# Graph attention and quantised FFN on one core: the next tile's first norm placed after kmat on VectorE, y work gated on kmat, x1 in two slots

**Trace summary.** One profiled execution on the slowest core, in us unless ns is written; L12 is line 12 of the kernel. 1 busy time (PEld: TensorE's weight loads), 2 busy tenths in 40 slices (PEclk: granted clock), 3 DMA queues, 4 the chain that ended last, 5 costly groups with the idle time before them and its releaser, 6 DMA issues.

```text
span 813.4 us, 12386 instructions
## 1 busy us (share of the span) xinstructions
PE 731.3 (90%) x3928; PEld 596.2 (73%) x3928; DVE 692.5 (85%) x1857; ACT 340.1 (42%) x593; POOL 217.5 (27%) x194
## 2 busy tenths in 40 slices
PE   7999997979979797997979899797988979799973
PEld 6878886868768686886868678686867868687751
DVE  4899979798897979979797997979799797978897
ACT  4423442534434353443535444253444425344351
POOL 0011024060421506033050603305060230605115
PEclk9999999999999999999999999999999999999997
DMA  7210101111020110202011020111102011100102
GB/s 261 104 53 1 53 1 52 52 52 52 0 103 0 52 52 25 78 0 78 25 52 52 0 103 0 55 48 52 52 0 103 0 52 52 52 0 1 53 0 104
DMA packets 20081, 39.08 MB, mean 48 GB/s; under 512 B 992, under 2 KB 1120, under 8 KB 20064
## 3 DMA queue, kind: packets, MB, share of 16 engines
q1 hardware_dynamic: 20064, 38.87, 13.6%
HBM read 22.09 MB, written 16.78 MB: 48 GB/s over the span
## 4 chain that ended last, share of the span: by engine, by line
PE 54%; DVE 36%; issue 7%; ACT 1%; DVEq 1%; DMA 1%; SPq 0%; POOL 0%
PE ring L306 35%; PE gram L402 11%; DVE ae L824 7%; DVE st L691 4%; DVE hT_lo L679 3%; DVE y_lo L679 3%; DVE ae L840 2%; DVE ae L801 2%; DVE deg L831 2%; PE ring L437 2%; PE ring L333 2%; DVE coef L838 2%; DVE ae L818 1%; PE ring L354 1%; DVE kmat L842 1%
## 5 line engine op out<-in xcount | busy, mean ns | idle before, releaser
L529 ACT ACTIVATE y_hi<-ring 128x512 fp32r<-128x512 f32 x130 | 77.8, 600 | 162.3 <-PE ring L306 159.4
L306 PE MATMUL ring<-wvo_hi,hT_lo 128*128 128x512 f32 x256 | 101.9, 398 | 0.0
L306 PE MATMUL ring<-wvo_hi,hT_hi 128*128 128x512 f32 x256 | 100.9, 394 | 0.9 <-DVE y_lo L679 0.9
L306 PE MATMUL ring<-wvo_lo,hT_hi 128*128 128x512 f32 x256 | 101.1, 395 | 0.0
L1022 POOL TENSOR_TENSOR rstd<-ve,minus_half 128x4 f32<-128x4 f32 x16 | 16.2, 1012 | 313.3 <-DVE ve L697 313.3
L679 DVE TENSOR_TENSOR y_lo<-ring,y_hi 128x512 fp32r<-128x512 f32 x130 | 84.5, 682 | 7.9 <-ACT y_hi L529 7.7
L1041 POOL TENSOR_TENSOR rstd<-ve,minus_half 128x2 f32<-128x2 f32 x32 | 22.4, 701 | 222.2 <-DVE ve L697 222.2
L1032 POOL TENSOR_TENSOR y<-y,x 128x512 f32<-128x512 f32 x60 | 80.0, 1333 | 4.7
L1030 POOL TENSOR_TENSOR y<-y,rhs_scale 128x512 f32<-128x512 f32 x60 | 79.4, 1323 | 0.0
L402 PE MATMUL gram<-y_lo,hT_hi 128*128 128x256 f32 x256 | 72.3, 283 | 0.0
L402 PE MATMUL gram<-y_hi,hT_hi 128*128 128x256 f32 x256 | 72.3, 283 | 0.0
(11 more groups left out here) (150 smaller groups left out, 1779.4 us busy)
## 6 DMA issues: line engine op xcount, KB each, us to landing
xr<-in_x_dram SPq DMA_DIRECT2D x16, 1024.0 KB, 5.3
out_dram<-y SPq DMA_DIRECT2D x15, 1024.0 KB, 4.3
xr<-in_L_gnn_W_lang_dram SPq DMA_DIRECT2D x4, 256.0 KB, 5.6
y<-in_L_gnn_W_O_dram SPq DMA_DIRECT2D x1, 1024.0 KB, 8.1
xr<-in_L_gnn_W_grav_dram SPq DMA_DIRECT2D x1, 1024.0 KB, 10.3
x<-in_L_gnn_W_V_dram SPq DMA_DIRECT2D x1, 1024.0 KB, 13.7
y<-in_L_ffn_rhs_dram SPq DMA_DIRECT2D x1, 1024.0 KB, 8.3
out_dram<-xr SPq DMA_DIRECT2D x4, 256.0 KB, 2.1
```

The lines of the kernel that those rows point to most:

```text
L306: mm = nc.tensor.matmul(dst, lhs(a, k), rhs(b, k), start=(n == 0), stop=(n == last))
L529: return nc.scalar.activation(dst, src, ACT.Copy)
```

**Timings so far.**

| what | number |
|---|---|
| median of 3 runs | 814.73 us (814.16 to 816.69) |
| span of the profiled execution | 813.4 us |
| TensorE busy | 731.3 us (90%) |
| VectorE busy | 692.5 us (85%) |
| ScalarE busy | 340.1 us (42%) |
| GpSimd busy | 217.5 us (27%) |
| TensorE idle before the transposes of kmat (L437), all tiles | 58.3 us, released by VectorE's kmat (L842) |

**Reference program.**

```python
def layer1(h, adj):                      # h = layernorm(x)
    z_l, z_g, v = h @ W_lang.T, h @ W_grav.T, h @ W_V.T
    zn = z_l / norm(z_l)
    A_l = max(zn @ zn.T, 0) * not_eye
    A_g = exp(-d2(z_g) / (2 * sigma * sigma)) * not_eye
    K = w * row_stochastic(A_l * adj) + (1 - w) * row_stochastic(A_g * adj)
    return (K @ v) @ W_O.T

def layer2(h, rhs):                      # h = layernorm(x)
    q_lhs, lhs_scale = int8_rows(h)      # absmax / 127 of each row
    q_rhs, rhs_scale = int8_columns(rhs)
    return (q_lhs @ q_rhs) * lhs_scale * rhs_scale

x = x + layer1(layernorm(x), adj)
x = x + layer2(layernorm(x), L0_ffn_rhs)
```

**Change tried.** On VectorE the first-norm statistics of tile i+1 move from the head of step i to between and behind the two halves of `x1_rows`, and the rows h move from before and after the edge weights to between the second layer's rounding steps. On GpSimd `y_rows` starts only once kmat of the step's tile is done, and the factor of the first norm comes after those of the second. x1 gets two slots, by tile parity, so that the wait of `x1_rows` for the last tile's y falls away. The store of a tile becomes two stores of two graphs, each with its own semaphore, and `center` waits for the half it overwrites. A memset of one column goes in between x1 and its statistics.

```diff
         y_hi, y_lo = sb("y_hi", [P, C, G, 2, N], F32R), sb("y_lo", [P, C, G, 2, N], F32R)
         half_gram = sb("half_gram", [P, G, 2, N])
         v_hi, v_lo = sb("v_hi", [P, G, D], F32R), sb("v_lo", [P, G, D], F32R)
-        x1 = sb("x1", [P, G, D])
+        x1 = sb("x1", [P, 2, G, D])
         q = sb("q", [P, G, D], BF16)
         qT = sb("qT", [P, G, C, N], BF16)
         y = sb("y", [P, G, D])
 
-        def x1_of(t):
-            return h if isinstance(t, int) and t == LAST else x1
+        def x1_row(t, g):
+            return x1[:, bass.ds(t % 2, 1), g].rearrange("p a d -> p (a d)")
 
         def y_of(t, g):
             return xr[:, (LAST - 2) % XRING, g, :] if isinstance(t, int) and t == LAST else y[:, g, :]
...
             sp.dma_start(raw_rhs[:], ffn_rhs.rearrange("(c p) f -> p c f", p=P)).then_inc(rhs_loaded, 16)
 
             def store(t):
-                sp.wait_ge(y_ready, G * (t + 1))
-                sp.dma_start(out_rows[:, bass.ds(t, 1)].rearrange("p a g d -> p (a g) d"), y[:]).then_inc(stored, 16)
+                for half in range(2):
+                    s = slice(2 * half, 2 * half + 2)
+                    sp.wait_ge(y_ready, G * t + 2 * half + 2)
+                    sp.dma_start(out_rows[:, bass.ds(t, 1), s].rearrange("p a g d -> p (a g) d"), y[:, s]).then_inc(stored[half], 16)
 
             def load(t):
                 slot = t % XRING
...
                     sp.wait_ge(y_ready, G * LAST + g // 2 + 1)
                 else:
                     sp.wait_ge(last_y_ready, (g + 1) // 2)
-                sp.dma_start(out_rows[:, LAST, g], y_of(LAST, g)).then_inc(stored, 16)
-            sp.wait_ge(stored, 16 * (T - 1 + G))
+                sp.dma_start(out_rows[:, LAST, g], y_of(LAST, g)).then_inc(last_stored, 16)
+            for half in range(2):
+                sp.wait_ge(stored[half], 16 * (T - 1))
+            sp.wait_ge(last_stored, 16 * G)
 
 
         @block.tensor
...
 
             def center(t, half):
                 act.wait_ge(neg_mean_ready, 2 * t + half + 1)
-                if half == 0 and not (isinstance(t, int) and t in (0, LAST)):
-                    act.wait_ge(stored, 16 * t)
+                if not (isinstance(t, int) and t in (0, LAST)):
+                    act.wait_ge(stored[half], 16 * t)
                 for g in (2 * half, 2 * half + 1):
-                    nc.scalar.activation(cen_of(t, g), x1_of(t)[:, g, :], ACT.Identity, bias=neg_mean[:, g:g + 1]).then_inc(cen_ready, 1)
+                    nc.scalar.activation(cen_of(t, g), x1_row(t, g), ACT.Identity, bias=neg_mean[:, g:g + 1]).then_inc(cen_ready, 1)
 
             def q_round(t, half):
                 act.wait_ge(qmul_ready, 2 * t + half + 1)
...
 
             def x1_rows(t, half):
 
-                dst = x1_of(t)
+
                 for g in (2 * half, 2 * half + 1):
-                    if not (isinstance(t, int) and t in (0, LAST)):
-                        dve.wait_ge(y_ready, G * (t - 1) + g + 1)
                     dve.wait_ge(kv_done, G * t + g + 1)
-                    nc.vector.tensor_tensor(dst[:, g, :], bank("kv", g)[:], tile_x(t, g), ALU.add).then_inc(x1_ready, 1)
+                    nc.vector.tensor_tensor(x1_row(t, g), bank("kv", g)[:], tile_x(t, g), ALU.add).then_inc(x1_ready, 1)
                 dve.wait_ge(x1_ready, G * t + 2 * half + 2)
-                ln_stats(lambda g: dst[:, g, :], st2, mv2, ve2, (st2_ready, mv2_ready, ve2_ready), t, half)
+                nc.vector.memset(wait_slot[:], 0.0)
+                ln_stats(lambda g: x1_row(t, g), st2, mv2, ve2, (st2_ready, mv2_ready, ve2_ready), t, half)
                 dve.wait_ge(mv2_ready, G * t + 2 * half + 2)
                 s = slice(2 * half, 2 * half + 2)
                 nc.vector.tensor_scalar(neg_mean[:, s], mv2[:, s, 0], -1.0, None, ALU.mult).then_inc(neg_mean_ready, 1)
...
                 prev = not (isinstance(i, int) and i == 0)
                 t = i - 1
 
-                if not (isinstance(i, int) and i == 1):
+                if prev:
+                    norms(t)
+                else:
                     ln1_stats(i + 1, 0)
                     ln1_stats(i + 1, 1)
-                if prev:
-                    norms(t)
-                ln1_rows(i + 1, (0, 1))
+                    ln1_rows(i + 1, (0, 1))
                 y_lo_chunk(i, "yl", 0)
                 if prev:
                     language_edges(t)
...
                 y_lo_chunk(i, "yg", 1)
                 if prev:
                     kT_lo_part(t)
-                    ln1_rows(i + 1, (2, 3))
                     y_lo_chunk(i, "yg", 2)
                     y_lo_chunk(i, "yg", 3)
                     x1_rows(t, 0)
+                    ln1_stats(i + 1, 0)
                     x1_rows(t, 1)
+                    ln1_stats(i + 1, 1)
                     scales(t, 0)
                     v_lo_rows(i, 0)
                     scales(t, 1)
                     v_lo_rows(i, 1)
                     q_rows(t, 0)
+                    ln1_rows(i + 1, (0, 1))
                     v_lo_rows(i, 2)
                     q_rows(t, 1)
+                    ln1_rows(i + 1, (2, 3))
                     v_lo_rows(i, 3)
                     qT_rows(t, 0)
                 else:
...
                     rhs_chunk(2)
                     v_lo_rows(i, 3)
                     rhs_chunk(3)
-                    ln1_stats(2, 0)
-                    ln1_stats(2, 1)
                 for k in range(C - 1):
                     hT_lo_chunk(i + 1, k)
                 if prev:
...
 
             rstd1_rows(0)
 
-            def y_rows(t):
-
+            def y_rows(t, after):
+
+
+                pool.wait_ge(k_ready, after + 1)
                 for g in range(G):
                     pool.wait_ge(ffn_out, G * t + g + 1)
                     nc.gpsimd.tensor_tensor(y[:, g, :], y[:, g, :], rhs_scale[:], ALU.mult).then_inc(ffn_scaled, 1)
                     pool.wait_ge(ffn_scaled, G * t + g + 1)
-                    nc.gpsimd.tensor_tensor(y[:, g, :], y[:, g, :], x1[:, g, :], ALU.add).then_inc(y_ready, 1)
+                    nc.gpsimd.tensor_tensor(y[:, g, :], y[:, g, :], x1_row(t, g), ALU.add).then_inc(y_ready, 1)
 
             def inverse_norms(t):
                 pool.wait_ge(sqf_ready, t + 1)
...
 
             def body(i):
                 prev = not (isinstance(i, int) and i == 0)
-                rstd1_rows(i + 1)
                 if prev:
                     inverse_norms(i - 1)
                     if not (isinstance(i, int) and i == 1):
-                        y_rows(i - 2)
+                        y_rows(i - 2, i - 1)
                     rstd2_rows(i - 1, 0)
                     rstd2_rows(i - 1, 1)
+                    rstd1_rows(i + 1)
                 else:
+                    rstd1_rows(i + 1)
                     pool.wait_ge(rhs_steps, 1)
                     nc.gpsimd.partition_all_reduce(rhs_amax_all, rhs_amax, P, RMAX).then_inc(rhs_all, 1)
 
             steps(pool, body)
 
             inverse_norms(LAST - 1)
-            y_rows(LAST - 2)
+            y_rows(LAST - 2, LAST - 1)
             rstd2_rows(LAST - 1, 0)
             rstd2_rows(LAST - 1, 1)
             inverse_norms(LAST)
             rstd2_rows(LAST, 0)
             rstd2_rows(LAST, 1)
-            y_rows(LAST - 1)
+            y_rows(LAST - 1, LAST)
             for g in range(0, G, 2):
                 pool.wait_ge(ffn_out, G * LAST + g + 1)
-                nc.gpsimd.tensor_tensor(y_of(LAST, g), y_of(LAST, g), x1_of(LAST)[:, g, :], ALU.add).then_inc(y_ready, 1)
+                nc.gpsimd.tensor_tensor(y_of(LAST, g), y_of(LAST, g), x1_row(LAST, g), ALU.add).then_inc(y_ready, 1)
 
 
 # ---- launch: one core; inputs and outputs as the reference has them ----
```

More of the change, by code:

```diff
@@ L140, in adj_gnn_ffn_kernel @@
         q_scales = sb("q_scales", [P, 2, G])
-        raw_l, raw_g, raw_v, raw_o = xr[:, 1], xr[:, 2], x1, y
+        raw_l, raw_g, raw_v, raw_o = xr[:, 1], xr[:, 2], x1[:, 0], y
         raw_rhs = y
@@ L188, in adj_gnn_ffn_kernel @@
         qscale_ready, qinv_ready, qmul_ready, qround_ready, q_ready = (sem(n) for n in ("qscale_ready", "qinv_ready", "qmul_ready", "qround_ready", "q_ready"))
-        ffn_out, ffn_scaled, y_ready, last_y_ready, stored = (sem(n) for n in ("ffn_out", "ffn_scaled", "y_ready", "last_y_ready", "stored"))
+        ffn_out, ffn_scaled, y_ready, last_y_ready, last_stored = (sem(n) for n in ("ffn_out", "ffn_scaled", "y_ready", "last_y_ready", "last_stored"))
+        stored = [sem(f"stored{half}") for half in range(2)]
         def rows(ap):
@@ L258, in _ @@
             sp.dma_start(xr[:, 0], x_rows[:, 0]).then_inc(x_loaded, 16)
-            sp.dma_start(raw_v[:], w_v.rearrange("(c p) d -> p c d", p=P)).then_inc(wv_in, 16)
+            sp.dma_start(raw_v, w_v.rearrange("(c p) d -> p c d", p=P)).then_inc(wv_in, 16)
             sp.wait_ge(st1_ready, 1)
@@ L1005, in _ @@
                     dve.wait_ge(ffn_out, G * last + g + 1)
```

(2 more changed lines are left out.)

**Estimate beforehand.** TensorE was taken to bound the kernel, apart from its idle time before kmat. Gain 5.6 us less 1.8 us given back, net 3.8 us over 14 steps, is 53 us; plus about 5 us: 58 us, so 757 us, range 740 to 778.

**Effect.** Faster: a run takes 8.5% less time than it did.

The changed kernel takes 746.25 us (745.84 to 747.44, 4 runs) against 814.66 us, a ratio of 0.9155 with a 95% interval of 0.9142 to 0.9169: 68.4 us less.

What follows compares the result with a forecast made beforehand.

Steps and rivals of the forecast that it cites:

- The main cause: GpSimd's y work beside VectorE's edge weights: forecast as one of two reasons for late kmat, some 5 us of hold-ups spared.
- the moved statistics: VectorE's statistics ahead of the edge weights, the other reason: moving them starts the edge weights about 1.2 us earlier.
- The gross gain: TensorE at kmat: idle time of 4.27 us and the slow products after it go, about 5.6 us a step.
- The slow start: TensorE's next few products after the idle time run at 0.63 us instead of 0.39, about 1.3 us more a step.
- The working to kmat: VectorE before kmat: 1.2 us earlier start, h rows gone, some 5 us of hold-ups spared; kmat made near 414.5 us.
- The give-back: VectorE from x1 to h's transposes: moved work and 1.0 to 1.6 us delay give 1.8 us new idle a step.
- 5 us more for the last tile: A further gain of about 5 us at the last tile, beside the 53 us from 14 steps.
- The other side: Late y work and store hold back ScalarE's centring; TensorE waits over 5.6 us a step for h: 818 us; slower, chance 0.03.

**Why the prediction was right in direction and 11 us too cautious.**

**The main cause.** The kernel became faster because GpSimd's y work (the column scale and the last sum of the second layer's output) no longer runs beside VectorE's edge weights. Before, an edge product on e_raw took 998 ns on average and deg, a sum of eight columns, 994 ns; after, 286 and 167. With one wait added to the old kernel and nothing else, so that y work starts only when the matrix kmat is made, it took 750.3 us, against 815.7 without it; with all of the change but that wait it took 804.2 us. The forecast named this cause, but as one of two, and gave the moved statistics the same standing. It did not ask whether either alone would do. The hold-ups cost more than the 4.27 us that TensorE was idle: with the wait alone kmat was ready 2.0 us before TensorE came to it. So taking them away was enough, and what was moved on top of it brought nothing there and cost time elsewhere.

**How the hold-up works, as the traces show.** In the kernel before, deg started at 416.37 us and ended at 417.48, and the GpSimd instruction under way ended at 417.45; in the changed kernel ve ended at 393.00 us, the GpSimd instruction at 392.98. Held beside y work are sums and products with both inputs in SBUF (edge products on e_raw, deg, coef) and tensor_scalar instructions in SBUF (wr, ve, neg_mean, h rows). Not held beside it are those that read PSUM (y_lo 0.68 us, edge products 0.28 us), bn_stats (0.69 us), the one-column memset (0.06 us) and the reciprocal of eight columns (0.20 us). The Trainium skill, SBUF — State Buffer, section Who interferes with whom, states this rule: a VectorE instruction with two SBUF inputs contends with a GpSimd instruction that reads SBUF, one in a two-port mode contends with GpSimd too, and whoever issues first has the shared ports for its whole instruction while the other waits. The traces agree for the instructions with two SBUF inputs, for those that read PSUM and in the ends of the held ones; whether the held tensor_scalar instructions run in a two-port mode no trace shows. One thing the traces do not bear out: beside GpSimd's short power instructions, on two or four columns, instructions of the held kinds kept their own length. With the wait for kmat alone, a pair of h rows took 1.00 us though it began inside one, and in the changed kernel the second ve of the same step took 0.17 us inside one:

```profile
394.58 0.17 DVE L702 TENSOR_SCALAR ve<-mv 128x2 f32<-128x2 f32 x1
```

```profile
394.40 0.71 POOL L1048 TENSOR_TENSOR rstd<-ve,minus_half 128x2 f32<-128x2 f32 x1
```

**The gross gain: right.** Idle time before the transposes of kmat (4.27 us a step) and the slow products after it were to go, 5.6 us a step. With the order of VectorE put back and all else changed the step fell from 47.85 to 42.02 us, 5.83 us. The slow start was put at 1.3 us and measured 1.35 us (3.89 us from the start of the transposes to the first product of K v, 2.54 in the changed kernel). Products overlap when TensorE does not stop, so the stop cost 4.44 us between starts (4.67 us against 0.23) where the profile shows 4.27 idle; 4.44 and 1.35 make up nearly all of the 5.83. The working to kmat does not add up, without harm: starting 1.2 us earlier, losing h rows of 1.96 us and being spared 5 us would bring kmat from 420.8 us to 412.6, and the forecast wrote 414.5, 2.2 us ahead of TensorE. Measured were 2.05 us ahead, since VectorE, once it was faster, waited for TensorE and ScalarE on the way (1.09 us before the edge products, for one). The slow products go with TensorE's granted clock: 0.52 (the level of 1.2 GHz) for 3 us after 4.2 us without work, with products of 0.63 us; 1.00 (2.4 GHz) at the same place in the changed kernel, with products of 0.40 us.

**The give-back: right in kind, too large in size; this is the term that was mis-sized.** The 5.5 us of statistics and h rows that were moved behind kmat now lie between x1 and the transposes of h, and y work delays a small instruction there. The forecast had 1.8 us of new idle time a step, a slow start included; measured were 0.67 us, 8.7 us in all, and the step is 0.89 us longer (42.91 us against 42.02 with VectorE's old order). There was no slow start: the granted clock stays at 1.00 behind this short stop, and the other 0.22 us is mostly the overlap of products that the stop takes away. The forecast let y work delay several small instructions by 1.0 to 1.6 us in sum. The trace shows one held, the small instruction that writes ve, by 0.61 us; memset and bn_stats beside y work pass freely, and by the time of the next ve the y work is done. With GpSimd's y work cut to 8 columns the wait for h fell to 0.23 us a step, the step to 42.47 us and the kernel to 735.0 us. So of the 0.89 us the hold-up is 0.44 and the moved work 0.45 by itself: it left no slack, nearly as forecast (within 0.3 us). The sum then goes: 5.83 gained less 0.89 given back is 4.94 us a step, in 14 steps 69.2 us, against the 68.4 us measured. The forecast had 3.8 us a step, 53 us, and 5 us more for the last tile. The steps brought 16 us more than that, and the 5 us were not there: from the transposes of the last kmat to the end the kernel takes 33.3 us before and 33.2 after. The two errors have opposite signs, so the 11 us by which the forecast was off is partly luck.

**The moved statistics: the part that the forecast didn't price.** The forecast counted them as a gain ahead of kmat and never set that gain, given the wait, against what they cost later. With the wait for kmat in place they were worth less than nothing: with the old order put back the kernel took 734.2 us, 12.1 us less than the change. Without the wait, they and the rest of the change (second slot, half stores) gave 11.5 us.

**The other side: didn't come.** Late y work holding up the centring until TensorE waits over 5.6 us was the case for a slower kernel. The store does hold the centring up when it is whole: with the wait for kmat alone, and one store for the whole tile, ScalarE waited 11 us a step for the store to land. But VectorE and TensorE had slack for nearly all of that, and TensorE stood idle for it 0.45 us in 11 steps and 5.1 us once. Half stores take most of that away: with them, the old order and one slot of x1, the kernel took 738.1 us against 750.3.

**What to carry to other kernels.**

When VectorE is late and its small instructions take about as long as one GpSimd instruction, move the GpSimd work to a stretch in which VectorE reads PSUM or has slack, before moving VectorE's own work; one wait gave 65 of 68 us here. After the first cause is taken away, measure again before keeping the second cure: work moved behind the critical point comes to lie before the next one. And when work is delayed, follow its result: here the store of y set when ScalarE could go on, and stores in halves were worth some 12 us once the y work was late.

**What the runs showed of the hardware that was not expected.**

- A tensor_scalar that writes two numbers in each partition (ve, neg_mean) is held until GpSimd's instruction ends, whatever its own size: 0.78 and 1.28 us against 0.16 to 0.17. With VectorE's old order and the wait for kmat, neg_mean ends at 389.57 us, the GpSimd instruction under way (from 388.24, 1.30 us) at 389.54:

```profile
388.29 1.28 DVE L864 TENSOR_SCALAR neg_mean<-mv 128x2 f32<-128x2 f32 x1
```

```profile
388.24 1.30 POOL L1038 TENSOR_TENSOR y<-y,x 128x512 f32<-128x512 f32 x1 [0.18 <-POOL y L1036]
```

- Taking nearly all of GpSimd's y work out of the x1 stage was worth 11.3 us of 746. Of these, 5.7 us came in 13 steps (0.44 us each), in which the one held instruction was one of 0.17 us, held by 0.61 us; nearly nothing had slack there.
- With one slot of x1, an h pair of 1.0 us (alone) was held over two GpSimd instructions in a row, 3.1 us, in six steps; with two slots it was held over one, 1.97 us.
